# A vision block with three-part bf16 scores: the last image's scores in four PSUM banks, and a reordered last slot and tail

## The edit

In the last slot the scores rotate over four banks (the two of before and two of the three that held the scores for the maxima), and run up to two heads ahead of the step number; head h waits for the exponential of head h-4. Image 2's token transposes, output turn, projection and residual take earlier steps, and its statistics (`variance2`) come into the slot. Image 1's norm takes earlier steps, and its transposes and their copy, which stood in the tail, come into the slot too. Of the two feed-forward parts of image 0 one stays in the slot, at step 5; the other goes behind the last projection. In the tail, image 2's norm stands ahead of `normalise` of image 3's second half on DVE, image 2's `size2` ahead of image 3's statistics, and one feed-forward part of image 2 behind the matmul for gamma.

```diff
+LAST_FF = (5, )
+LAST_SCORES = [[0], [1], [2, 3], [4, 5]] + [[h + 2] for h in range(4, H - 2)] + [[], []]
...
+                self.last = s == NI - 1
+                self.o_tokens = (1, 4) if self.last else (5, 6)
+                self.o_norm = (3, 5) if self.last else (6, 7)
+                self.o_turn = 6 if self.last else 9
+                self.o_turned = 8 if self.last else 10
+                self.o_proj = (9, 10) if self.last else (13, 14)
+                self.o_res = 11 if self.last else 15
+                self.z_stats, self.z_made, self.z_size = (0, 3, 9) if self.last else (3, 9, 13)
...
+        def score_bank(i, h):
+            banks = ps_s + ps_m[1:] if i == NI - 1 else ps_s
+            return banks[h % len(banks)]
... ACT
-                    if h == 15 and t.has(-2) and t.s < NI - 1:
+                    if h == (13 if t.last else 15) and t.has(-2):
                         evac_zT(t.img(-2), ps_a)
...
             evac_last_attT(0)
-            evac_zT(i - 2, ps_m[2])
             evac_last_attT(1)
-            evac_zT(i - 1, ps_a)
+            evac_zT(i - 1, ps_m[2])
             evac_zT(i, ps_a)
... DVE
-                    if h == 13 and t.has(-2):
+                    if h == t.z_size and t.has(-2):
                         size2(t.img(-2))
-                    if h == 15 and t.has(-1):
+                    if h == t.o_res and t.has(-1):
                         residual(t.img(-1))
+                    if t.last and h == 12:
+                        variance2(t.img(-1))
...
             i = NI - 1
-            variance2(i - 1)
+            normalised2_whole(i - 1, [h2[:, i - 1, c] for c in range(QC)])
             normalise(i, 1, ps_b)
-            normalised2_whole(i - 1, [h2[:, i - 1, c] for c in range(QC)])
+            size2(i - 1)
...
-            normalised2_whole(i, [ps[:, 0:E] for ps in ps_s], between=lambda: size2(i - 1))
+            normalised2_whole(i, [ps[:, 0:E] for ps in ps_s])
             size2(i)
... PE
-                if H * i + h >= 2:
+                if i == NI - 1 and h in (2, 3):
+                    pe.wait_ge(max_ok, H * NI + h - 4)
+                elif i == NI - 1 and h >= 4:
+                    pe.wait_ge(exp_ok, H * i + h - 3)
+                elif H * i + h >= 2:
                     pe.wait_ge(exp_ok, H * i + h - 1)
...
-                    if t.has(0):
-                        scores(t.img(0), h)
+                    for to_score in LAST_SCORES[h] if t.last else [h] * t.has(0):
+                        scores(t.img(0), to_score)
...
-                    if h in (6, 10, 14) and t.has(0):
+                    if h in ((5, 9, 13) if t.last else (6, 10, 14)) and t.has(0):
                         values(t.img(0), h // 4 - 1)
...
-                    if t.s == NI - 1:
-                        if h in (8, 10):
-                            feed_forward(0, h // 10)
+                    if t.last:
                         if h == 13:
-                            pe.wait_ge(attT_ok, t.img(-1) + 1)
+                            pe.wait_ge(zT_ok, t.img(-2) + 1)
                             tokens(t.img(0), 0, ps_a)
-                    if h == 15 and t.has(-2) and t.s < NI - 1:
+                        if h in LAST_FF:
+                            feed_forward(0, LAST_FF.index(h))
+                    if h == (11 if t.last else 15) and t.has(-2):
                         pe.wait_ge(attT_ok, t.img(-1) + 1)
                         pe.wait_ge(zb_ok, t.img(-2) + 1)
                         transposes(ps_a, z[:, t.img(-2) % 2]).then_inc(zT_ps, 1)
...
-            pe.wait_ge(zb_ok, i - 1)
-            transposes(ps_m[2], z[:, i % 2]).then_inc(zT_ps, 1)
             for c in range(QC):
                 last_residual(c)
...
             pe.wait_ge(zb_ok, i)
-            transposes(ps_a, z[:, (i - 1) % 2]).then_inc(zT_ps, 1)
+            transposes(ps_m[2], z[:, (i - 1) % 2]).then_inc(zT_ps, 1)
+            for c in range(len(LAST_FF), QC):
+                feed_forward(i - 3, c)
             for c in range(QC):
                 feed_forward(i - 2, c)
-            for c in range(QC):
-                feed_forward(i - 1, c)
+            feed_forward(i - 1, 0)
             pe.wait_ge(zb_ok, i + 1)
-            pe.wait_ge(zT_ok, i)
             transposes(ps_a, z[:, i % 2]).then_inc(zT_ps, 1)
... the matmul for gamma
+            feed_forward(i - 1, 1)
             for c in range(QC):
                 feed_forward(i, c)
```

More of the change, by code:

```diff
@@ L576, in slot @@
                             act.wait_ge(pv_ps, 4 * i + h // 4 - 1)
-                        act.activation(flat(prob[:, h % 8]), ps_s[h % 2][:], ACT.Exp, scale=SCALE
+                        act.activation(flat(prob[:, h % 8]), score_bank(i, h)[:], ACT.Exp, scale=SCALE
                                        ).then_inc(exp_ok, 1)
@@ L606, in slot @@
                         evac_oT(t.img(0), (h - 7) // 4)
-                    if h == 10 and t.has(-1):
+                    if h == t.o_turned and t.has(-1):
                         act.wait_ge(attT_ps, t.img(-1) + 1)
@@ L859, in normalised2, with normalised2_whole @@
                 last.then_inc(z_ok, 1)
-            def normalised2_whole(i, tokens, between=None):
+            def normalised2_whole(i, tokens):
                 dve.wait_ge(var2_ok, i + 1)
@@ L868, in normalised2_whole @@
                 link(last)
-                if between:
-                    between()
                 dve.wait_ge(rs2_ok, i + 1)
@@ L887, in slot @@
                         piece(t.img(1), h)
-                    if h == 3 and t.has(-2):
+                    if h == t.z_stats and t.has(-2):
                         variance2(t.img(-2))
@@ L906, in slot @@
                         back_columns(dve, 1, 0).then_inc(rec_ok, 1)
-                    if h in (6, 7) and t.has(-1):
-                        normalise(t.img(-1), h - 6, ps_a if h == 6 else ps_b)
+                    if h in t.o_norm and t.has(-1):
+                        bank = t.o_norm.index(h)
+                        normalise(t.img(-1), bank, (ps_a, ps_b)[bank])
                     if h == 8 and t.s == FIRST_SLOT + 2:
@@ L912, in slot @@
                         ternary()
-                    if h == 14 and t.s == NI - 1:
+                    if h == 14 and t.last:
                         normalise(t.img(0), 0, ps_a)
-                    if h == 9 and t.has(-2):
+                    if h == t.z_made and t.has(-2):
                         normalised2(t.img(-2))
@@ L1025, in scores @@
                     pe.wait_ge(mrow_in[i % 2], 64 * (i // 2) + 32 * (h // HC + 1))
-                if H * i + h >= 2:
+                if i == NI - 1 and h in (2, 3):
[3 more added lines that the diff above has]
+                elif H * i + h >= 2:
                     pe.wait_ge(exp_ok, H * i + h - 1)
                 for c in range(QC):
-                    last = pe.matmul(ps_s[h % 2][:, c * T:(c + 1) * T], ks[i % 2][0:KM, h, c * P:(c + 1) * P],
+                    last = pe.matmul(score_bank(i, h)[:, c * T:(c + 1) * T], ks[i % 2][0:KM, h, c * P:(c + 1) * P],
                                      qs[i % 2][0:KM, h], start=True, stop=True)
@@ L1197, in project_out_steps @@
                 i = t.img(-1)
-                if h == 5:
+                if h == t.o_tokens[0]:
                     if t.has(2):
@@ L1207, in project_out_steps @@
                     tokens(i, 0, ps_a)
-                if h == 6:
+                if h == t.o_tokens[1]:
                     if t.has(0):
@@ L1213, in project_out_steps @@
                     tokens(i, 1, ps_b)
-                if h == 9:
+                if h == t.o_turn:
                     if t.has(2):
@@ L1218, in project_out_steps @@
                     transposes(ps_a, att).then_inc(attT_ps, 1)
-                first, last = (13, 14) if t.has(1) else (15, 15)
-                if h == first:
+                if h == t.o_proj[0]:
                     pe.wait_ge(attT_ok, i + 1)
@@ L1224, in project_out_steps @@
                     by_token(ps_b, attT, wo, 0)
-                if h == last:
+                if h == t.o_proj[1]:
                     by_token(ps_b, attT, wo, 1).then_inc(proj_ps, 1)
```

## The program it belongs to

```python
h = tokens(x)                                  # Haar analysis, gates, synthesis
xn = layernorm(h)
q, k, v = xn @ Wq, xn @ Wk, xn @ Wk            # 16 heads of 16
h = h + softmax(q k^T * scale) v @ Wo + bo
xn = layernorm(layernorm(h), 1e-3) * ln_gamma + ln_beta
beta = mean(abs(weight))
w_q = clip(round(weight / (beta + EPS)), -1, 1)
gamma = max(abs(xn))                           # over the whole batch that one program holds
y = clip(xn * 128 / gamma, -128 + EPS, 128 - EPS) @ w_q * (gamma * beta / 128)
h = h + y
```

## The kernel as it stood

| what | value |
|---|---|
| time, median of 3 runs (lowest to highest) | 153.52 us (153.38 to 154.01) |
| the profiled execution's own time | 153.34 us |
| its span, on the slowest of 8 cores | 151.6 us (all cores 150.0 to 151.6) |
| busy over the span | PE 114.2, DVE 114.1, ACT 66.5, POOL 50.9 us |
| 117.0 to 134.0 (the last slot) | of 17.00 us: PE 15.51, ACT 11.36, DVE 6.90 busy |
| 134.0 to 138.7 (to the last projection) | of 4.70 us: PE 4.66, DVE 3.78, ACT 1.70 busy |
| 138.7 to 143.6 (last norm, maximum) | of 4.90 us: PE 4.44, DVE 4.11, ACT 1.32 busy |
| 143.6 to 151.6 (last products, output) | of 8.00 us: PE 4.59, DVE 5.23, ACT 2.87 busy |

### Its profile

The page is one execution under the profiler, slowest core; times in us unless marked ns, Lnnn a source line. Parts: engine busy times, 40 slices in busy tenths (PEclk is TensorE's granted clock), DMA queues, the critical chain, the costliest instruction groups (busy, mean ns, idle before and its releaser), DMA issues.

```text
span 151.6 us, 2610 instructions; the slowest of 8 cores (150.0 to 151.6 us)
## 1 busy us (share of the span) xinstructions
PE 114.2 (75%) x882; PEld 81.1 (53%) x882; DVE 114.1 (75%) x298; ACT 66.5 (44%) x142; POOL 50.9 (34%) x67
## 2 busy tenths in 40 slices
PE   0000104999895897899998998999899798999891
PEld 0000103777682584676684665556566365667780
DVE  1689799768798799799668779868995551187893
ACT  3002050003614112276779747566483866632260
POOL 2519929955953305041613400001060106022000
PEclk9999999999999789999999999999999999999999
DMA  3999300600365898581565455033000000000007
GB/s 116 251 278 325 110 0 0 138 0 0 104 173 139 211 206 212 175 239 46 138 177 159 128 174 173 4 104 106 0 5 1 1 3 4 0 0 4 2 1 276
DMA packets 13394, 15.86 MB, mean 105 GB/s; under 512 B 2116, under 2 KB 10436, under 8 KB 13252
## 3 DMA queue, kind: packets, MB, share of 16 engines
q1 hardware_dynamic: 13284, 15.67, 37.0%
q10 hardware_dynamic: 96, 0.02, 0.1%
HBM read 10.34 MB, written 4.19 MB: 96 GB/s over the span
## 4 chain that ended last, share of the span: by engine, by line
PE 52%; DVE 15%; DMA 10%; POOL 7%; ACT 6%; issue 4%; SPq 4%; DVEq 0%; POOLq 0%; ACTq 0%
PE ps_o L1044 9%; PE ps_s L1029 8%; PE ps_m L1016 6%; DMA gw<-gate_w 6%; DVE negm L812 5%; PE ps_a L981 4%; PE ps_b L988 4%; PE ps_m L1146 4%; SPq L363 3%; PE ps_a L974 3%; PE ps_b L981 2%; DMA parts_scratch<-parts 2%; DMA ks<-parts_scratch 2%; POOL prob L427 2%; ACT parts L506 2%
## 5 line engine op out<-in xcount | busy, mean ns | idle before, releaser
L812 DVE TENSOR_REDUCE negm<-ps_m 128x2 f32<-128x512 f32 x64 | 41.4, 682 | 11.5 <-PE ps_m L1016 11.4
L577 ACT ACTIVATE prob<-ps_s 128x512 f32<-128x512 f32 x64 | 36.8, 599 | 18.5 <-PE ps_s L1029 18.0
L1016 PE MATMUL ps_m<-ks,qs 96*128 96x256 bf16 x128 | 25.0, 281 | 2.1 <-DMA ks<-parts_scratch 2.0
L1029 PE MATMUL ps_s<-qs,ks 98*128 98x256 bf16 x128 | 24.1, 274 | 1.7 <-ACT prob L577 1.4
L1068 PE MATMUL ps_s<-w_attn,ident 128*128 128x256 f32 x42 | 13.1, 464 | 9.2 <-DVE img L307 9.2
L1044 PE MATMUL ps_o<-prob,vaug 128*32 128x256 f32 x256 | 17.1, 385 | 0.0
L1029 PEld LDWEIGHTS ps_s<-qs,ks 98*128 98x128 bf16 x128 | 10.5, 97 | 10.9 <-ACT prob L577 6.9
L449 POOL TENSOR_TENSOR parts<-res,parts 128x512 bf16<-128x512 f32 x7 | 8.4, 1202 | 21.8 <-ACT parts L506 21.8
L1068 PEld LDWEIGHTS ps_s<-w_attn,ident 128*128 128x128 f32 x42 | 9.6, 238 | 10.9 <-issue 9.3
L1016 PEld LDWEIGHTS ps_m<-ks,qs 96*128 96x128 bf16 x128 | 12.5, 101 | 5.4 <-DMA ks<-parts_scratch 2.6
L469 POOL TENSOR_SCALAR rs<-mv 128x2 f32<-128x2 f32 x4 | 0.8, 193 | 38.0 <-DVE mv L849 38.0
(11 more groups left out here) (150 smaller groups left out, 216.4 us busy)
## 6 DMA issues: line engine op xcount, KB each, us to landing
parts_scratch<-parts SPq DMA_DIRECT2D x8, 256.0 KB, 2.8
qs<-parts_scratch SPq DMA_DIRECT2D x16, 128.0 KB, 2.8
ks<-parts_scratch SPq DMA_DIRECT2D x16, 128.0 KB, 2.8
gw<-gate_w SPq DMA_DIRECT2D x1, 1152.0 KB, 9.7
img<-x SPq DMA_DIRECT2D x2, 512.0 KB, 7.9
h<-img SPq DMA_DIRECT2D x8, 128.0 KB, 2.8
parts_scratch<-parts SPq DMA_DIRECT2D x8, 128.0 KB, 2.4
ks<-parts_scratch SPq DMA_DIRECT2D x16, 64.0 KB, 2.8
```

The source lines that it names most:

```text
L577: act.activation(flat(prob[:, h % 8]), ps_s[h % 2][:], ACT.Exp, scale=SCALE).then_inc(exp_ok, 1)
L812: dve.tensor_reduce(negm[:, i % 2, half, c, 2 * j:2 * j + 2], scores, AX.X, ALU.max, negate=True).then_inc(max_ok, 1)
L1016: last = pe.matmul(ps_m[g % 3][:, j * T:(j + 1) * T], qs[i % 2][0:KS, 2 * pair + j, c * P:(c + 1) * P], ks[i % 2][0:KS, 2 * pair + j], sta ...
L1029: last = pe.matmul(ps_s[h % 2][:, c * T:(c + 1) * T], ks[i % 2][0:KM, h, c * P:(c + 1) * P], qs[i % 2][0:KM, h], start=True, stop=True)
```

## On the chip

The edit saved 1.4% of the run time.

The changed kernel takes 151.43 us (median of 10, 150.97 to 152.66), the kernel before 153.77 us on the same chips (153.13 to 154.52): ratio 0.9855, 95% interval 0.9824 to 0.9887, which is 1.7 to 2.7 us less. The profiled execution took 151.27 us, its span is 149.5 us.

The account below looks back on a forecast made before the run. PE was taken to bound the kernel from the last slot to the last products, so only its idle time could be won: 0.94 + 0.77 - 0.2 = 1.5 us, from 153.52 to 152.0 us, 8 times in 10 between 151.2 and 152.9 us.

Parts of the forecast that it names:

- the two score pauses: Last slot, PE: two pauses of 0.47 us waiting for the exponential that frees a score bank both go, winning 0.94 us.
- the pause behind the last transposes: Tail: PE's 0.77 us wait for ACT's copy is filled by one feed-forward part of image 2, about 0.87 us.
- new waits on ACT: Last heads of the slot: ACT, with about 12.7 us of work, comes close to PE; 0.2 us set against the gain.
- image 2's norm ahead of the normalisation that the last projection needs: Tail, DVE: late inputs delay the last projection by up to 1.75 us, giving 153.8 us; slower by over 0.5%: 0.07.
- image 0's second part, moved behind the last projection: Slot to tail: 16 matmuls still stand ahead of the last transposes, so this alone shifts PE's work and wins nothing.
- DVE's norm of image 3: Tail: its shorter DVE path is hidden behind the 16 matmuls ahead of the last transposes.

## Looking back

### Why the prediction was right on the side and low on the size

It forecast 152.0 us, a gain of 1.5; measured were 151.43 us and a ratio of 0.9855, a gain of 1.7 to 2.7 us. The mechanism was right: the same matmuls, fewer waits on PE between them. Of 27.23 us of PE from the slot's last maxima to the first correction matmul, 25.18 us were left on all eight cores.

The main cause, in the terms of that stretch, is that the scores no longer wait for a bank that ACT's exponential still reads. In the kernel before these were two pauses of 0.63 us each, by the starts of the matmuls, and three short ones of 0.28 us together: 1.54 us. The second cause is one feed-forward part that left the slot, 0.87 us: as many matmuls as before stand between the last projection and the last transposes, since a part of image 2 left that place, and this one now fills the pause in which PE waited for ACT's copy, at 0.07 us more behind the last transposes. Image 1's transposes moved within the stretch, 0.44 us out of the tail and 0.44 into the slot. Against it stand two new waits: 0.13 us for a copy by ACT at the end of the slot, and 0.12 us for DVE ahead of the last projection. Together 1.54 + 0.87 - 0.07 - 0.13 - 0.12 = 2.09 us; measured 2.05.

Point by point:

- The prediction sized the two score pauses at 0.94 us, from the idle time that the timeline prints. This is the term that was too small. That idle time begins when the preceding matmul's pipeline has drained, but an unhindered PE would have started its next matmul before; by the starts the two pauses are 1.26 us, and with three short waits of the same kind 1.54 us. Four banks alone in the old order took 1.04 us off and left a wait of 0.47 us for another copy by ACT.
- It put the pause behind the last transposes at 0.77 us, filled by a part of image 2. Putting that part back ahead of them cost 0.79 us. Right.
- It set 0.2 us for new waits on ACT, at about 12.7 us of ACT's work in the slot. ACT was busy for 11.69 us from 117.0 to 132.1, and one new wait on it came, of 0.13 us: the last values product of that stretch stands behind ACT's copy of the output (rows below). Elsewhere in the slot it is ACT that waits for PE, up to 0.87 us at a time. A second new wait, of 0.12 us, was on DVE. That the two together come near 0.2 us is luck.
- It named image 2's norm ahead of the normalisation that the last projection needs as the way to a slower kernel, by up to 1.75 us. The order does delay it, but since image 2's residual also came earlier, only by 0.12 us.
- It held that image 0's second part, moved behind the last projection, only shifts work and wins nothing, and that DVE's norm of image 3 is hidden there. The second half is true only because of the first: with both parts in the slot the 12 matmuls left there do not cover DVE, PE waits 0.21 and 0.49 us for it, and the stretch is 0.56 us longer. With the move of image 2's part undone instead, PE has its pause back and the stretch is 0.79 us longer. So the move of image 0's part, put at nothing by itself, is worth 0.56 us with the other move in place; a kernel with neither was not run.
- What it did not see is that the score part and the reordering depend on each other. The score part alone took 0.65 us off the slot (time 0.9980 of before, interval 0.9945 to 1.0015); the reordering without it added 1.5 us to the slot (time 1.0119 of before), and so did the reordering with four banks but no head scored ahead (time 1.0105). Together they took off 1.80. Without heads scored ahead PE waits for ACT several times in the reordered slot, the longest time 1.32 us ahead of the last heads' values products: image 2's projection, which stood between these and their scores, has left that place, and it is where it hid ACT's exponentials. Scores made two heads ahead hide them again. That it is the projection was read from the order of the matmuls; no run moved it back alone. And scores two heads ahead in the old order ask for head 8 before its row maxima have landed: PE stood idle for 0.73 us, and the transfer of these maxima landed 0.09 us ahead of head 8 on every core.

ACT in the changed slot, idle before each exponential in brackets, and at the end the copy of the output with the values product that waits for it:

```profile
124.15 0.60 ACT L592 ACTIVATE prob<-ps_s 128x512 f32<-128x512 f32 x1 [0.87 <-PE ps_s L1048]
...
127.52 0.60 ACT L592 ACTIVATE prob<-ps_s 128x512 f32<-128x512 f32 x1 [0.55 <-PE ps_s L1048]
...
128.61 0.60 ACT L592 ACTIVATE prob<-ps_s 128x512 f32<-128x512 f32 x1 [0.49 <-PE ps_s L1048]
...
130.38 0.66 PE L1071 MATMUL ps_a<-ident,oT 128*128 128x128 f32 x4
130.54 0.41 ACT L521 ACTIVATE oT<-ps_o 128x256 f32<-128x256 f32 x1
...
131.10 1.07 PE L1063 MATMUL ps_o<-prob,vaug 128*32 128x256 f32 x16
```

Where it waits for nothing, a values product starts 0.53 us behind the first of four matmuls ahead of it (118.80 and 119.33); here it is 0.72 us. Of the 0.19 us more, 0.06 is between the four matmuls themselves, and 0.13 is the wait for the copy, which ends at 130.95.

Why one late head holds up all that follows: the trace shows PE's matmuls in the order in which they were issued, so that with the scores two heads ahead in the old order the values product of 121.78 us stood behind the 0.73 us of head 8. The Trainium skill says so in "PSUM — Partial Sum Buffer", section "Engine vs sequencer instructions": matmuls start and complete in program order. The trace agrees.

### What to carry to other kernels

When the engine that sets the time is in order and never lacks work, count a pause from the starts of the matmuls, not from the idle column: here 0.63 us against 0.47 each. Before moving work away from between a producer's matmul and the matmul that reads the result two engines later, ask what it was hiding; here a reordering that moved a projection away cost 1.5 us by itself and won only together with scores issued two heads ahead. And a filler moved into one pause leaves a hole where it came from: with either of the two feed-forward moves undone, 0.56 or 0.79 us were lost.

### What the runs showed of the hardware

With the old scores in the changed kernel, PE waited for 1.32 us after a slot in which it had been busy nearly throughout (on one core 3.97 of the 4 us from 126 to 130, then 1.69 of 2 and 0.68 of 2). Shortly after PE had gone on, the granted clock went to 0.50 on two of eight cores for 3.4 us, and stayed at 1.00 on the others, which ran the same instructions: 29.87 against 28.37 us for the stretch. The same wait with four banks and no head scored ahead was followed by it on one core of eight. The level is the 1.2 GHz one. In "TensorE: Matmul & The Clock Gate", section "What's actually happening", the Trainium skill says that the clock's gate passes either half or all of the pulses; the row at 0.50 agrees, and the values between (0.92 and 0.72 over 2 us each) are of rows that hold both: on that core the clock was 0.50 from 133.7 to 137.1 us and 1.00 on either side.
